# An eight-core Strassen-Winograd transformer block: PSUM pairs by product, a 32-bit AND mask, B12 loaded in place, single silu and store buffers, fp16 integer weights

**Profiler page.** One profiled execution on the slowest core, in us unless ns is written; L12 is line 12 of the kernel. 1 busy time (PEld: TensorE's weight loads), 2 busy tenths in 40 slices (PEclk: granted clock), 3 DMA queues, 4 the chain that ended last, 5 costly groups with the idle time before them and its releaser, 6 DMA issues.

```text
span 3644.5 us, 40728 instructions; the slowest of 8 cores (3626.4 to 3644.5 us)
## 1 busy us (share of the span) xinstructions
PE 3547.8 (97%) x16560; PEld 1616.6 (44%) x16560; DVE 1733.0 (48%) x1298; ACT 317.9 (9%) x363; POOL 196.6 (5%) x371
## 2 busy tenths in 40 slices
PE   5999999999999999999999999999999999989998
PEld 3444444444444444444444444444444444434443
DVE  5544444444444444444333366665433433346655
ACT  4100000000000000000011100000000000001111
POOL 1000000000000000000000000000000011110000
PEclk8999999999999999999999999999999999999999
DMA  8788877887788888776666656557667787999997
GB/s 232 129 144 150 140 140 140 138 143 141 140 146 144 140 140 143 139 143 104 96 114 104 96 93 112 103 124 166 130 135 165 181 151 132 160 189 229 240 243 201
DMA packets 121673, 537.57 MB, mean 148 GB/s; under 512 B 12176, under 2 KB 34192, under 8 KB 91664
## 3 DMA queue, kind: packets, MB, share of 16 engines
q0 software_dynamic: 47808, 320.89, 57.2%
q1 hardware_dynamic: 71952, 191.53, 18.0%
q10 hardware_dynamic: 1728, 22.55, 1.9%
HBM read 757.73 MB, written 81.26 MB: 230 GB/s over the span
## 4 chain that ended last, share of the span: by engine, by line
PE 91%; DMA 7%; DVE 1%; issue 1%; ACT 0%; SPq 0%; POOL 0%; DVEq 0%; POOLq 0%; ACTq 0%
PE pr L479 90%; DMA wb<-wd 4%; DMA wb<-wm 2%; DMA xs<-x 2%; DVE wb L818 1%; PE pr L472 0%; ACT xn L593 0%; DVE bns L729 0%; ACT d L621 0%; ACT xop L603 0%; DVE d L905 0%; DVE d L898 0%; DVE d L889 0%; SPq L251 0%; PE pr L516 0%
## 5 line engine op out<-in xcount | busy, mean ns | idle before, releaser
L479 PE MATMUL pr<-xop,wb 128*128 128x512 f16 x11456 | 2477.1, 379 | 12.3 <-DVE wb L818 8.8
L479 PEld LDWEIGHTS pr<-xop,wb 128*128 128x128 bf16 x11456 | 1120.5, 98 | 1365.7 <-issue 19.1
L479 PE MATMUL pr<-hop,wb 128*128 128x512 bf16 x4816 | 1046.6, 380 | 32.0 <-DMA wb<-wd 32.0
L479 PEld LDWEIGHTS pr<-hop,wb 128*128 128x128 bf16 x4816 | 472.0, 98 | 606.4 <-issue 43.3
L769 DVE TENSOR_TENSOR wb<-wb,wb 128x4096 bf16<-128x4096 bf16 (+2 forms) x296 | 654.3, 2211 | 50.5 <-DMA wb<-wd 33.2
L889 DVE TENSOR_TENSOR u<-pr,u 128x1024 f32<-128x1024 f32 x142 | 173.9, 1225 | 870.0 <-PE pr L479 869.9
L889 DVE TENSOR_TENSOR c<-pr,u 128x1024 f32<-128x1024 f32 x84 | 102.9, 1225 | 272.2 <-PE pr L479 272.2
L383 POOL DMA_DIRECT2D wb<-wgu x172 | 91.3, 531 | 1936.4 <-PE pr L479 1879.4
L818 DVE TENSOR_TENSOR wb<-wb,me 128x2048 bf16<-128x2048 bf16 x64 | 143.7, 2288 | 73.0 <-DMA wb<-wm 73.0
L621 ACT ACTIVATE slb<-u,sgcol 128x512 f32<-128x512 f32 x84 | 56.1, 714 | 1167.0 <-DVE u L889 1167.0
L855 DVE TENSOR_REDUCE red<-mkb 128x32 f32<-128x1024 int32 x128 | 149.6, 1210 | 0.0
(11 more groups left out here) (63 smaller groups left out, 557.6 us busy)
## 6 DMA issues: line engine op xcount, KB each, us to landing
wb<-wgu POOLq DMA_DIRECT2D x172, 1024.0 KB, 12.7
mkb<-mask SPq DMA_DIRECT2D x128, 512.0 KB, 9.2
wb<-wd POOLq DMA_DIRECT2D x64, 896.0 KB, 9.9
wb<-wm POOLq DMA_DIRECT2D x32, 1024.0 KB, 9.7
wb<-wd POOLq DMA_DIRECT2D x32, 960.0 KB, 14.0
hT<-hx SPq DMA_DIRECT2D x43, 512.0 KB, 15.4
xs<-x SPq DMA_DIRECT2D x16, 1024.0 KB, 32.2
prb<-part SPq DMA_DIRECT2D x32, 512.0 KB, 14.2
```

What stands on the lines that cost most here:

```text
L479: ins = te.matmul(ps[:, m * 512:(m + 1) * 512], w[:, (m * kt + k) * 128:(m * kt + k + 1) * 128], x[:, k * 512:(k + 1) * 512], start=(first ...
```

**Old kernel.**

| what | value |
|---|---|
| time, median of 3 runs (lowest to highest) | 3668.16 us (3658.98 to 4023.32) |
| profiled execution, span of its slowest core | 3644.5 us |
| spans of the 8 cores | 3626.4 to 3644.5 us |
| mean granted TensorE clock, both dies | 0.993 |
| TensorE busy | 3547.8 us, 97% of the span |
| VectorE busy | 1733.0 us, 48% |
| ScalarE busy | 317.9 us, 9% |
| share of the chain of waits: TensorE, DMA | 91%, 7% |
| load of a gate or up weight block (1,024 KB), from issue to landing | 12.7 us, median |
| load of a block of hT (1,792 KB) at a turn | 19.7 us, median |
| load of a block of hT (1,920 KB) at a turn | 20.2 us, median |
| early load of B12 (1,792 KB) | 14.7 us, median |
| store of a group's hidden activations (512 KB) | 15.4 us, median |

**Reference program.**

```python
def block(x, weight, mask, w_gate, s_gate, w_up, s_up, w_down, s_down):
    # x: 4 x 2048 x 4096 float32; weight, mask: 4096 x 4096
    # w_gate, w_up: 11008 x 4096 int32 in [-127, 127]; w_down: 4096 x 11008 int32
    xn = layernorm(x)                       # no scale, no shift
    # a 32x32 block of the mask counts as kept when its sum is above 0
    s = xn @ (weight * elem_mask).T
    g = (xn @ w_gate.T) * s_gate
    u = (xn @ w_up.T) * s_up
    f = ((silu(g) * u) @ w_down.T) * s_down
    return x + s * silu(f)
```

**Modification.**

- The PSUM pairs no longer alternate by group: P1 and P2 use pair A, P6, P5 and P3 use pair B, P7 and P4 use pair C. The sum for block 21 starts from u3 and no longer from u2.
- The mask of blocks is no longer expanded by 32 matmuls with a matrix e32. It is kept as 32-bit words 0 or -1, written to DRAM by 32 small DMAs and read back for each masked group by four DMAs that repeat it over 32 partitions; the weight is ANDed with it, seen as 32-bit words.
- B12 is no longer loaded two groups ahead into a buffer of its own (hz). It is loaded twice at the turn, once into the place of T1 after P7 and once into the place of T3 after P3, and both are formed in place.
- silu has one buffer (sl) in place of two, the hidden activations' store buffer (hx) is single, and c21 is gone. The reading of the mask starts one group later, and the order of the mask loads and stores on the queue changes with it.
- The integer weights are kept as fp16, those of the masked product still as bf16.
- A path of quarter-size products (quarters, q1 to q4, e1 to e5) is written but never taken, since deep() returns False. It is left out below.

```diff
...
+def deep(n):
+
+    return False
+
...
+    d_mb = nc.dram_tensor("mb", [NMK, 4, 32, 16], I32, kind="Internal").ap()
...
         wb = [at(f"wb{i}", WB + i * 8192, 4096, BF16) for i in range(6)]
+        wh = [at(f"wh{i}", WB + i * 8192, 4096, F16) for i in range(6)]
         AC = WB + 6 * 8192
...
-        c21 = f4("c21", 12288)
-        sla = f4("sla", 16384)
-        slb = f4("slb", 20480)
-        so = [at(f"so{i}", AC + 16384 + 2048 * i, 1024, BF16) for i in range(4)]
-        hx = [at(f"hx{i}", AC + 24576 + 4096 * i, 2048, BF16) for i in range(2)]
-        mkb = [at(f"mkb{i}", AC + 32768 + 4096 * i, 1024, I32) for i in range(2)]
-        hz = at("hz", AC + 40960, KPAD * 512, BF16)
-        bmt = at("bmt", AC + 57344, 128, BF16)
-        e32 = at("e32", AC + 40960, 4096, BF16)
-        me = at("me", AC + 32768, 4096, BF16)
-        sgc = at("sgcol", AC + 57600, 2 * NGU, F32)
-        suc = at("sucol", AC + 57984, 2 * NGU, F32)
-        sdc = at("sdcol", AC + 58368, 32, F32)
-        idh = at("idh", AC + 58496, 128, F16)
+        sl = f4("sl", 12288)
+        so = [at(f"so{i}", AC + 8192 + 2048 * i, 1024, BF16) for i in range(4)]
+        hx = at("hx", AC + 16384, 2048, BF16)
+        mkb = [at(f"mkb{i}", AC + 20480 + 4096 * i, 1024, I32) for i in range(2)]
+        me = [at(f"me{i}", AC + 20480 + 2048 * i, 512, I32) for i in range(2)]
+        qah, qbh = at("qah", AC + 28672, 1024, F16), at("qbh", AC + 30720, 1024, F16)
+        qab, qbb = at("qab", AC + 28672, 1024, BF16), at("qbb", AC + 30720, 1024, BF16)
+        tq = {r: [at(f"tq{r}{i}", AC + 32768 + 12288 * k + 4096 * i, 2048, F16) for i in range(3)]
+              for k, r in enumerate(("T3", "T4"))}
+        bmt = at("bmt", AC + 57344, 128, I32)
+        sgc = at("sgcol", AC + 57856, 2 * NGU, F32)
+        suc = at("sucol", AC + 58240, 2 * NGU, F32)
+        sdc = at("sdcol", AC + 58624, 32, F32)
...
-        pr = [top.enter_context(nc.psum_tensor(f"pr{i}", [128, 1024], F32)) for i in range(4)]
-        prh = [p[:, :].bitcast(F16) for p in pr]
+        ps0 = top.enter_context(nc.psum_tensor("pr0", [128, 1024], F32))
+        ps1 = top.enter_context(nc.psum_tensor("pr1", [128, 1024], F32))
+        cd = top.enter_context(nc.psum_tensor("prc", [128, 2048], F32))
+        pA, pB, pC, pD = ps0[:, :], ps1[:, :], cd[:, 0:1024], cd[:, 1024:2048]
+        pr = [pA, pB, pC, pD]
+        prh = [p.bitcast(F16) for p in pr]
...
-        pa = lambda n: pr[2 * (n % 2)]
-        px = lambda n: pr[2 * (n % 2) + 1]
-        wslot = lambda n, r: wb[ROLE[n][r]]
...
+        wslot = lambda n, r: (wb if kind(n) == "mk" else wh)[ROLE[n][r]]
...
                     sy.wait_ge(v_hb, n + 1)
                     sy.dma_start(d_h[:, :, n, :].rearrange("o p c -> p o c"),
-                                 hx[n % 2][:, :].rearrange("p (o c) -> p o c", o=4)
-                                 ).then_inc(h_st[n % 2], 16)
+                                 hx[:, :].rearrange("p (o c) -> p o c", o=4)
+                                 ).then_inc(h_st, 16)
+
+                def me_load(g):
+                    if g >= 2:
+                        sy.wait_ge(v_m12, g - 1)
+                    for s in range(4):
+                        sy.dma_start(me[g % 2][32 * s:32 * s + 32, :],
+                                     bass.AP(d_mb.tensor, 2048 * g + 512 * s, [[0, 32], [1, 512]])
+                                     ).then_inc(me_ld[g % 2], 16)
 
 
                 sy.wait_ge(tt_s, 32)
+                mask_piece(0)
+                mask_piece(1)
                 for n in range(1, NGU + 1):
-                    if n <= 32:
-                        mask_piece(4 * (n - 1))
-                        mask_piece(4 * (n - 1) + 1)
                     h_store(n - 1)
                     if n <= 32:
                         mask_piece(4 * (n - 1) + 2)
                         mask_piece(4 * (n - 1) + 3)
-                    if n == 36:
-                        sy.dma_start(e32[:, :], d_e32).then_inc(e_ld, 16)
+                    if n <= 31:
+                        mask_piece(4 * n)
+                        mask_piece(4 * n + 1)
+                    if n == 37:
+                        sy.wait_ge(v_bm, 1)
+                        for a in range(4):
+                            for s in range(8):
+                                p = 32 * a + 4 * s
+                                sy.dma_start(
+                                    bass.AP(d_mb.tensor, 16 * s + 4 * a,
+                                            [[512, 4], [128, 4], [2048, 8], [1, 4]]),
+                                    bmt[p:p + 4, :].rearrange("p (c g t) -> p c g t", c=4, g=8)
+                                ).then_inc(mb_st, 16)
+                    if n == 39:
+                        sy.wait_ge(mb_st, 16 * 32)
+                        me_load(0)
+                        me_load(1)
 
...
@@ -342,9 +394,6 @@
 
                 def fin_load(b):
                     g, i = b // 4, b % 4
-                    if b < 2:
-
-                        sy.wait_ge(v_tx, 12)
                     if b >= 2:
...
-                def mask_expand(r):
-
-                    n = 37 + r
-                    te.wait_ge(e_ld, 16)
-                    te.wait_ge(v_bm, 1)
-                    te.wait_ge(v_21, n - 1)
-                    if r >= 1:
...
-                    for q, (wr, xr) in enumerate(PROD):
-                        if q == P1:
-                            if kd == "mk":
...
+                    def operand(xr):
+                        if kd != "dn":
+                            return xop[XSLOT[xr]]
+                        p = dpass(n)
+                        if dgrp(n) == 0:
+                            if xr[0] == "B":
+                                te.wait_ge(xo_ld[HBLK[xr]], 16 * (p + 1))
                             else:
-                                te.wait_ge(w_ld[ROLE[n]["A11"]], WLD[(n, "A11")])
-                            if n == 1:
-                                te.wait_ge(a_12, 1)
-                            elif n >= 3:
-                                te.wait_ge(v_12, n - 2)
-                            elif n == 2:
-                                te.wait_ge(a_11, 1)
-                        elif q == P6:
-                            te.wait_ge(v_s2, n)
-                            if n == 1:
-                                te.wait_ge(v_t, 3)
-                                te.wait_ge(v_hb, 1)
-                            elif n == 2:
-                                te.wait_ge(v_ha, 1)
-                            else:
-                                te.wait_ge(v_21, n - 2)
-                            if 38 <= n <= 41:
-                                te.wait_ge(a_me, n - 37)
-                        elif q == P2:
-                            if kd == "mk":
-                                te.wait_ge(v_m12, n - N_MK0 + 1)
-                            else:
-                                te.wait_ge(w_ld[ROLE[n]["A12"]], WLD[(n, "A12")])
-                            te.wait_ge(a_p1, n)
-                        elif q == P7:
-                            te.wait_ge(v_s3, n)
-                            te.wait_ge(v_u2, n)
-                            if n == 1:
-                                te.wait_ge(v_t, 4)
-                        elif q == P5:
-                            te.wait_ge(v_s1, n)
-                            if kd == "dn" and dpass(n) == 2:
-                                te.wait_ge(v_pp, blk_no(n, 0) + 1)
-                            else:
-                                te.wait_ge(a_11, n + 1)
-                        elif q == P4:
-                            if kd == "mk":
-                                te.wait_ge(v_m22, n - N_MK0 + 1)
-                            else:
-                                te.wait_ge(w_ld[ROLE[n]["A22"]], WLD[(n, "A22")])
-                            te.wait_ge(v_u3, n)
+                                te.wait_ge(v_tx, 4 * p + {"T1": 1, "T2": 2, "T4": 3, "T3": 4}[xr])
+                        return hop[DSLOT[p][xr]]
+
+                    if kd == "mk":
+                        te.wait_ge(v_m11, n - N_MK0 + 1)
+                    else:
+                        te.wait_ge(w_ld[ROLE[n]["A11"]], WLD[(n, "A11")])
+                    if kind(n - 1) == "dn" and dpass(n - 1) == 2:
+                        te.wait_ge(v_pp, blk_no(n - 1, 0) + 1)
+                    else:
+                        te.wait_ge(a_11, n)
+                    product(pA, wslot(n, "A11"), operand("B11"), kt, True)
+
+                    te.wait_ge(v_s2, n)
+                    if n == 1:
+                        te.wait_ge(v_t, 3)
+                        te.wait_ge(v_ha, 1)
+                    else:
+                        te.wait_ge(v_12, n - 1)
+                    product(pB, wslot(n, "S2"), operand("T2"), kt, True)
+
+                    if kd == "mk":
+                        te.wait_ge(v_m12, n - N_MK0 + 1)
+                    else:
```

(268 more changed lines are left out.)

296 lines of the change are left out of this document (210 added, 86 removed).

**Estimate beforehand.** TensorE was taken to bound the kernel, with 91% of the span, so only gaps counted: -8.8 (mask) - 1.8 (expanding matmuls) + 18 (turns) = about +7 us. Predicted 3675 us, range 3648 to 3708.

**Outcome.** Slower: a run takes 1.1% more time than it did.

| what | before | after |
|---|---|---|
| median of 6 runs (lowest to highest) | 3665.89 us (3658.98 to 4023.32) | 3719.81 us (3676.80 to 4353.84) |
| ratio after to before, 95% interval | | 1.0112 [1.0060, 1.0163] |
| profiled execution, span of each core | 3626.4 to 3644.5 us | 3664.2 to 3700.4 us |
| TensorE idle at the three turns (waits of 0.5 us or more), median of 8 cores | 18.4 us | 60.0 us |

The kernel became 1.1% slower, which is about 41 us of 3666. The ratio leaves out one run before and two after in which one half of the chip or both ran slower at a lower clock; without them the medians are 3663.61 and 3704.97 us. In the profile after, cores 0 and 1 were granted a clock of 0.81 from about 100 to 250 us (0.86 on core 0 over 100 to 300 us), although TensorE had no gap there, and lost some 30 us by it.

A forecast was written before the change was run, and what follows sets the result against it.

The forecast's parts named there:

- the mask: Masked-weight groups: TensorE's 8.8 us wait for the mask multiplication all counted as gained, the AND taking about half of 4.5 us.
- the expanding matmuls: Groups with eight mask-expanding matmuls: dropping all 32 saves 1.8 us in all.
- the cost at the turns: Three turns to a new down-projection pass: B12 no longer lies ready; 20 us loads and longer weight waits cost 18 us.
- PSUM is off the path: Evictions keep two products or more before PSUM is rewritten, except P6 after P3's eviction, one product (6.9 us) between; no cost.
- what was called free: Sums in fp16 cost the same; single hx's store waits for mask sums but lands about when hx is next written.

**Why the prediction was right on the direction and wrong on the size.**

**The outcome and its main cause.** The forecast was 3675 us, 7 us slower than before and within 2%. The kernel came out 1.0112 times as long [1.0060, 1.0163], about 41 us, within 2% and slower. The median of the four runs behind that ratio, 3705.0 us, lies 3 us inside the range of 3648 to 3708; that of all six, 3719.8 us, lies above it. So the range held by its width, not by the sum, and a rise of 7 us was too thin a margin for the direction to count for much. The main cause is the late load of B12 at the three turns to a new pass of the down projection: TensorE's idle time there rose from 18.4 to 60.0 us. With B12 loaded two groups ahead again and every other part of the change in place, the kernel took 0.9983 times the time of the kernel before [0.9947, 1.0019]. With that one part put into the kernel before, it took 1.0101 times [1.0054, 1.0149].

**Right on core 0, less elsewhere: the mask.** The prediction counted all 8.8 us that TensorE waited for the mask multiplication as gained, because the multiplication (4.5 us for a block) pushed A12 past the two products that cover it, and an AND on half as many elements takes half. The AND took 1.22 us for a half block instead of 2.29 us, and the wait on core 0 fell from 8.8 to 0.6 us. On the other cores there was less to gain: 1.5 to 5.4 us before, and 0.7 us or nothing after. The sum took core 0's 8.8 us for the whole kernel. The page "VectorE: DVE Perf Modes" of the Trainium skill, section "The TRN2 errata — SBUF-src ops pay a fixed extra latency per instruction", gives (N+151)/0.96 ns for a two-tensor addition in fp32, an estimate of 1224 ns for 1024 elements; this trace agrees with 1222 ns for an AND of 32-bit words. By the same formula 2048 elements are an estimate of 2291 ns, and the bf16 multiplication with the repeated mask took 2286 ns.

**Right: the expanding matmuls.** The 32 matmuls that expanded the mask were put at 1.8 us in all, 0.44 us for each of four groups, and the groups that had 48.79 us now have 48.35. Together with the mask this was to give 10.6 us before the down projection. Core 2 starts it 7.1 us earlier than before (2546.88 against 2553.93), or 10.3 us without its new 3.3 us wait for weights, more than the 6.7 us that these two terms explain on that core; where the rest comes from is open. The gain differs by core: core 3 starts it 1.7 us later than before (2549.61 against 2547.91), with a new wait for weights of 3.8 us.

**Wrong in size: the cost at the turns.** This is the step that failed. The sum gave the three turns 18 us: 5 to 7 for the first, 3 to 5 for the second, 5 to 8 for the third. TensorE's idle time there rose from 18.4 to 60.0 us in the median of the cores: by 12.6, 17.2 and 11.4 us. Four things were missed.

- The load was slower than the 20 us that were used. On core 2 B12 took 24.4 us from its issue after P7 at the first turn and 33.6 us at the second. Such times were not new: before, the loads of hT took 12.7 to 32.1 us on that core, and the three at the second turn had a median of 24.2. The step took the median over all turns for a load at the most crowded one.
- The first turn got a wait for A11's load, 3.4 us in the median, where it had none.
- VectorE works in order, and its queue between B12 and P6 was 16.2 us and not 11: T4 (3.9 us) and the eviction of P3 (1.2 us) stood in it as well, for the reason given below under PSUM.
- A stall has a tail. After the first one the 28 matmuls of P1 took 9.00 us against 6.21 us at full clock, and in the 100 us from 2530 the granted clock was 0.91 on core 2, against 1.00 before. The sum had no term for it. By the rows below it comes to an estimated 8 us over the three turns on core 2.

The rows of core 2 for 100 us at each turn, before and then after (us, busy time and count of PE, PEld, DVE, ACT, POOL, granted clock, DMA share, GB/s):

```profile
2530.00:2630.00 100.00, 99.58 (x457) 45.37 (x464) 47.21 (x25) 4.05 (x4) 4.77 (x9) 1.00 0.73 160
2860.00:2960.00 100.00, 90.91 (x407) 40.87 (x414) 45.24 (x24) 4.06 (x4) 7.81 (x12) 0.95 0.87 190
3230.00:3330.00 100.00, 85.23 (x381) 38.25 (x388) 55.32 (x34) 8.72 (x12) 6.44 (x10) 0.93 1.00 206
```

```profile
2530.00:2630.00 100.00, 88.94 (x386) 38.78 (x384) 42.99 (x22) 4.05 (x4) 4.22 (x8) 0.91 0.70 156
2860.00:2960.00 100.00, 75.69 (x335) 33.37 (x334) 36.06 (x19) 4.05 (x4) 5.11 (x9) 0.88 0.81 194
3230.00:3330.00 100.00, 77.07 (x348) 34.27 (x346) 44.80 (x24) 5.21 (x7) 8.13 (x12) 0.88 0.92 210
```

Some records of matmuls are missing, so the weight loads (PEld), one for each matmul, are the better count: 80, 80 and 42 fewer than before. At 6.04 us for 28 (from the start of one product to the start of the next) these 202 are an estimated 44 us of work. The idle time on core 2 rose by 35.3 us (58.3 against 23.0), and the remaining 8 us are the slow matmuls behind the gaps.

**Wrong at the turns: PSUM is off the path.** The prediction saw that P6 now waits for the eviction of P3 with only P1 between, and called that harmless. In an ordinary group it is. At a turn VectorE reaches that eviction last, behind T4, and P6 started at 2931.35 us although S2 was ready at 2926.2 us. With P6 in a PSUM pair of its own the idle time of the first two turns fell from 12.6 to 7.9 and from 24.4 to 20.7 us, while the kernel still took 1.0109 times the time of before [1.0065, 1.0153]. So this is a real but small part, and the late load is what makes it visible.

**Late for its reader, or late for others.** Both happen. At the first two turns TensorE waits for VectorE, which waits for B12; with the block loaded ahead and the same bytes copied between DRAM buffers, these waits were gone, and ones for weights stood in their place (13.5 and 16.5 us of idle time at the two turns, against 12.6 and 24.4). At the third turn it is contention alone: A11's load was asked for 17.6 us before the end of the group, as before, and by the time that it had landed, T1 and T2 were done. A11's load took 31.6 us before on core 2, 34.6 us with one late load of B12 and 40.2 us with two. The Trainium skill, page "DMA: Bandwidth & Descriptors", section "Queues, rings and completion order", says that each DMA engine takes turns between its queue rows packet by packet. The growth of A11's load with each further load on ScalarE's queue agrees; which packets went when was not looked at. The size of the contention at the first two turns is not settled either, since the copies that stood for the loads were heavier than these.

**Right: what was called free.** fp16 weights: with bf16 weights put back the changed kernel took 1.0099 times the time of before [1.0061, 1.0138], and the lowered clock in the first 300 us of a pair of cores came there as well (granted clock 0.85, where 0.86 was seen with fp16). Nor does the loss need that clock: with only one of the two late loads of B12 left, three runs in which every core kept a mean clock of 0.986 or more took 3680.1 to 3681.7 us, beside 3637.9 to 3643.6 us for the kernel before. The single store buffer and silu buffer: in the changed kernel's chain the gate and up groups start every 48.35 us, which is the time of their 224 matmuls, so nothing waited there, and on core 2 VectorE waited 0.9 us in all for the store of the single buffer. And the changed kernel with B12 loaded ahead, which has all of these, lost nothing that can be measured.

**What to carry to other kernels.**

A buffer that holds a block early buys two things, the time of the load and the place of its traffic; taking it away moves 1.8 MB loads into a stretch in which three such loads already run. Cost such a load at the slowest that the trace shows for its kind, then walk the engine's queue in order from its landing to the operation that TensorE waits for, evictions included, and add the slow matmuls behind each gap. A wait that is read on one core is gained on that core: read it on all of them, since another may end last after the change. A wait on an eviction that looks free in the steady state has to be looked at again where the evicting engine itself stands still.

**What the runs showed of the hardware.**

The granted clock fell with short stalls. At the first turn on core 2 it was 0.50 from 2547 to 2551 us, behind a wait of 3.3 us, and 1.00 again from 2553, and 0.91 over the 100 us from 2530. Behind waits of 3.3 and 7.8 us there, 28 matmuls took 9.00 us and 56 took 15.18 us, where 28 take 6.21 us at full clock. The multiplication of 16-bit elements by a mask with repeated elements (2286 ns for 2048) cost as much for an element as the AND of 32-bit words (1222 ns for 1024), so the words halved the time of the mask. There is a third value besides 0.50 and 1.00: cores 0 and 1 of one profile were granted 0.81 from about 100 to 250 us with TensorE busy throughout, and 1.00 afterwards, while the other cores had 1.00 at the same work. It came with fp16 and with bf16 weights.
